# Gathers of the second edge stage made ahead, in the attention, and kept in memory; GpSimd takes part of the products

**Profiler page.** One profiled execution on the slowest core, in us unless ns is written; L12 is line 12 of the kernel. 1 busy time (PEld: TensorE's weight loads), 2 busy tenths in 40 slices (PEclk: granted clock), 3 DMA queues, 4 the chain that ended last, 5 costly groups with the idle time before them and its releaser, 6 DMA issues. The chain is left out here.

```text
span 3166.3 us, 56740 instructions
## 1 busy us (share of the span) xinstructions
PE 2048.2 (65%) x15503; PEld 1458.1 (46%) x15503; DVE 1797.2 (57%) x3851; ACT 1035.1 (33%) x3259; POOL 1488.5 (47%) x1511
## 2 busy tenths in 40 slices
PE   5440000079888898787688779966665565647997
PEld 1330000044444444665544368855555555635665
DVE  7610000055555555576489968878888887575332
ACT  1000000045554554232244310036555555411333
POOL 0877777666776667000000000047777777002554
PEclk8555555578898888888899889989999999858999
DMA  3100000055666556200001155456666666242333
GB/s 141 46 6 6 6 7 6 17 191 190 195 200 195 193 192 172 53 8 18 22 27 34 35 112 112 103 191 205 199 198 199 195 197 183 30 149 81 56 57 47
DMA packets 168660, 338.47 MB, mean 107 GB/s; under 512 B 40824, under 2 KB 103531, under 8 KB 168040
## 3 DMA queue, kind: packets, MB, share of 16 engines
q1 hardware_dynamic: 99944, 197.35, 19.6%
q0 software_dynamic: 68608, 139.81, 18.1%
HBM read 244.06 MB, written 92.96 MB: 106 GB/s over the span
## 5 line engine op out<-in xcount | busy, mean ns | idle before, releaser
L543 POOL DMA_INDIRECT e_g<-y_rows,dst_all x464 | 472.3, 1018 | 653.8 <-POOLq L1359 510.2
L543 POOL DMA_INDIRECT g<-z_rows,dst_all x464 | 441.0, 950 | 196.3 <-issue 131.0
L306 POOL DMA_INDIRECT rec_sorted<-rec_in,row x416 | 418.1, 1005 | 200.3 <-issue 130.7
L1963 ACT ACTIVATE e_ohs<-e_oh,rec 128x64 f32<-128x64 f32 x1392 | 359.3, 335 | 272.4 <-PE bank L2038 158.0
L2032 PE MATMUL bank<-e_prod,e_oh 128*64 128x128 f32 x928 | 197.4, 296 | 255.4 <-DVE e_prod L1994 248.6
L737 PE MATMUL bank<-ident,e_attr 128*32 128x128 f32 x116 | 36.0, 310 | 468.6 <-DVE e_w L686 450.3
L714 DVE TENSOR_TENSOR acc<-acc,bank 128x129 f32 x464 | 134.5, 290 | 303.4 <-PE bank L769 169.1
L682 DVE TENSOR_TENSOR x<-x,z 125x6400 f32<-125x6400 f32 x1 | 6.8, 6826 | 429.3 <-PEq L171 429.3
L769 PE MATMUL bank<-g,oh 128*64 128x129 f32 x1856 | 218.3, 326 | 48.3 <-DVE acc L714 37.5
L651 ACT ACTIVATE g<-g,rec 128x256 f32<-128x256 f32 x464 | 233.6, 504 | 26.1 <-DMA g<-z_rows,dst_all 22.9
L737 PEld LDWEIGHTS bank<-ident,e_attr 128*32 128x32 f32 x116 | 11.2, 96 | 498.2 <-DVE e_w L686 451.0
(11 more groups left out here) (428 smaller groups left out, 5171.7 us busy)
## 6 DMA issues: line engine op xcount, KB each, us to landing
w_rows<-e_wout SPq DMA_DIRECT2D x116, 512.0 KB
e_w<-w_rows SPq DMA_DIRECT2D x116, 512.0 KB
mx_shf<-q_rows SPq DMA_DIRECT2D x192, 125.0 KB, 3.2
ex_w<-in_L_ffn_W SPq DMA_DIRECT2D x16, 512.0 KB, 10.2
rec<-rec_sorted SPq DMA_DIRECT2D x2, 3712.0 KB, 12.1
g<-z_rows,dst_all POOLq DMA_INDIRECT x464
e_g<-y_rows,dst_all POOLq DMA_INDIRECT x464
rec_sorted<-rec_in,row POOLq DMA_INDIRECT x416, 2.1
```

What stands on the lines that cost most here:

```text
L306: nc.gpsimd.indirect_dma_start(out=c.rec_dram, out_offset=bass.IndirectOffsetOnAxis(ap=row[0:n, t:t + 1], axis=0), in_=rec_in[0:n, t, :], ...
L543: nc.gpsimd.indirect_dma_start(out=slots[j % UN], out_offset=None, in_=table, in_offset=bass.IndirectOffsetOnAxis(ap=c.dst_all[:, j:j + 1] ...
L1963: r = nc.scalar.activation(ohs[:, u % 4, d, :], oh[:, u % (2 * OG), :], ACT.Copy, scale=flat(rec, j)[:, R_SH + 1 + d:R_SH + 2 + d])
```

**Timings so far.**

| | us |
|---|---|
| median of 3 runs | 3159.12 |
| lowest, highest | 3149.3, 3171.51 |
| profiled execution's own time | 3168.11 |
| its span | 3166.3 |
| busy in the span: TensorE | 2048.2 (65%) |
| VectorE | 1797.2 (57%) |
| ScalarE | 1035.1 (33%) |
| GpSimd | 1488.5 (47%) |

**Reference program.**

```
xn = _layernorm(x, axis=-1)
x = x + _L1_gnn_ref(xn, edge_attr_8, edge_attr_4, ..., edge_index) + _L1_mix_ref(xn[None], ...)[0]
...
def _L1_gnn_ref(node_hiddens, edge_attr, edge_sh, ..., edge_index):
    ...
    ys = xs @ w1_s * inv
    yv = jnp.einsum('nud,uv->nvd', xv, w1_v) * inv
    src = edge_index[0]
    dst = edge_index[1]
    es = ys[dst]
    ev = yv[dst]
    sh0 = edge_sh[:, :1]
    sh1 = edge_sh[:, 1:]
    m0a = wA * es * sh0
    m0b = wD * jnp.einsum('eud,ed->eu', ev, sh1) * INV_SQRT3
    m1a = wB[:, :, None] * es[:, :, None] * sh1[:, None, :]
    m1b = wC[:, :, None] * ev * sh0[:, :, None]
    mid_s = jnp.concatenate([m0a, m0b], axis=1)
    mid_v = jnp.concatenate([m1a, m1b], axis=1)
    ns = jax.ops.segment_sum(mid_s, src, num_segments=N)
    nv = jax.ops.segment_sum(mid_v, src, num_segments=N)
    ...

def _L1_mix_ref(x, Wqkv, bqkv, Wproj, bproj, temperature):
    ...
    kv_mod = jnp.einsum('bhni,bhnj,bhne->bhije', kn, kn, vN)
    kv = jnp.einsum('bhnd,bhne->bhde', kn, vN)
    y = A * jnp.einsum('bhni,bhnj,bhije->bhne', qn, qn, kv_mod) + ...
    ...
```

**Patch.** The attention makes all node rows in a loop of its own ahead of the rest, and VectorE instead of ScalarE writes them out. Then, while the attention goes on, GpSimd gathers tiles 4 to 15 of each round of 16 (348 of 464) into a new buffer `far` of 16 tiles, which is taken out of memory that other buffers of the attention had had to themselves, and stores them to `g_rows` in batches of 8 tiles; a batch is stored after the third gather of the next one, and a half of `far` is used again when its store has landed. In the second edge stage GpSimd gathers tiles 0 to 3 of each round; SyncE loads the others, 4 tiles at a time. The 6 blocks of vector products are split: GpSimd makes 3 of them for every pair of tiles (`own`), VectorE the other 3 for two tiles in one instruction (`vectors`). Products are made two pairs ahead instead of one, and have 8 slots instead of 4. The zeroing of `bd` moves from GpSimd to VectorE, since `bd` now shares memory with `zt`.

```diff
@@ -45,6 +45,10 @@
 GR = UN // GM
 NB = 8
 ROUNDS = ST // UN
+FAR = UN // 2
+EARLY = ROUNDS * (UN - GM)
+BATCHES = -(-EARLY // FAR)
+SHARED = (0,1,2,3,4,5,6,7,)
 
 
 def each_round(engine, body):
...
@@ -545,6 +552,31 @@
             in_offset=bass.IndirectOffsetOnAxis(ap=c.dst_all[:, j:j + 1], axis=0)).then_inc(s_got[j % UN], 16)
 
 
+def far_count(b):
+    return min(EARLY - b * FAR, FAR)
+
+
+def gather_far(c, pool):
+
+    def store(b):
+        h, n = b % 2, far_count(b)
+        pool.wait_ge(c.s_far[h], (b // 2 * FAR + n) * 16)
+        pool.dma_start(c.g_dram[:, b * FAR:b * FAR + n, :], c.far[:, h * FAR:h * FAR + n, :]).then_inc(c.s_put[h], 16)
+
+    for b in range(BATCHES):
+        if b >= 2:
+            pool.wait_ge(c.s_put[b % 2], b // 2 * 16)
+        for u in range(far_count(b)):
+            e = b * FAR + u
+            j = e // (UN - GM) * UN + GM + e % (UN - GM)
+            c.nc.gpsimd.indirect_dma_start(
+                out=c.far[:, e % UN, :], out_offset=None, in_=c.y_dram,
+                in_offset=bass.IndirectOffsetOnAxis(ap=c.dst_all[:, j:j + 1], axis=0)).then_inc(c.s_far[b % 2], 16)
+            if u == 2 and b:
+                store(b - 1)
+    store(BATCHES - 1)
+
+
 def first_edges(c, acc):
 
 
...
@@ -1474,8 +1510,9 @@
                 nc.gpsimd.memset(mask[at, h, 0:HC], A / N)
                 last = nc.gpsimd.memset(mask[at, h, HC:GW], SC2 / N)
             last.then_inc(s_zero, 1)
-            pool.wait_ge(s_zero, 3)
-            nc.gpsimd.memset(bd[:, :, :, :], 0.0).then_inc(s_zero, 1)
+            for u in range(3):
+                pool.wait_ge(s_yd[u], 16 * ((NT + 2 - u) // 3))
+            gather_far(c, pool)
 
         @block.sync
         def _(sp):
...
@@ -1544,12 +1582,9 @@
 
             def first_products(t):
                 act.wait_ge(s_my, t + 1)
-                if t >= 3:
-                    act.wait_ge(s_yd[t % 3], t // 3 * 16)
-                y3 = BY[0:NP_, :].rearrange("p (k f) -> p k f", k=2)
-                nc.scalar.activation(yr[:, t % 3, :, :], y3[:, :, 0:P], ACT.Copy, scale=MUL ** -0.5)
+                y3 = bank[4 + t % 2][0:NP_, :].rearrange("p (k f) -> p k f", k=2)
                 nc.scalar.activation(c.z[:, t, :].rearrange("p (k f) -> p k f", k=2), y3[:, :, P:2 * P],
-                                     ACT.Copy, scale=MUL ** -0.5).then_inc(s_y, 1)
+                                     ACT.Copy, scale=MUL ** -0.5).then_inc(s_sc, 1)
 
             def square_k(t):
                 act.wait_ge(s_kv, t + 1)
...
@@ -1588,11 +1626,12 @@
 
             load(0)
             load(1)
-            for t in range(STEPS):
+            for t in range(NT):
                 if t + 2 < NT:
                     load(t + 2)
+                first_products(t)
+            for t in range(STEPS):
                 if t < NT:
-                    first_products(t)
                     square_k(t)
                 if 0 <= t - 1 < NT:
                     extend(t - 1)
...
@@ -1648,12 +1687,17 @@
             link(v.tensor_scalar(tq[:, :], tq[:, :], QS * QS, None, ALU.mult))
 
             def turned(t):
-                g = t // 4
-                if t % 4 == 0 and g >= 2:
-                    dve.wait_ge(s_mq, 2 * (g - 1))
                 dve.wait_ge(s_tp, t + 1)
-                v.tensor_copy(zt[:, g % 2, :, t % 4 * NP_:(t % 4 + 1) * NP_],
-                              BT[:, 0:2 * NP_].rearrange("p (k n) -> p k n", k=2)).then_inc(s_zt, 1)
+                v.tensor_copy(zt[:, :, t * NP_:(t + 1) * NP_],
+                              bank[2 + t % 2][:, 0:2 * NP_].rearrange("p (k n) -> p k n", k=2)).then_inc(s_zt, 1)
+
+            def rows_out(t):
+                dve.wait_ge(s_my, t + 1)
+                dve.wait_ge(s_sc, t + 1)
+                if t >= 3:
+                    dve.wait_ge(s_yd[t % 3], t // 3 * 16)
+                y3 = bank[4 + t % 2][0:NP_, :].rearrange("p (k f) -> p k f", k=2)
+                v.tensor_scalar(yr[:, t % 3, :, :], y3[:, :, 0:P], MUL ** -0.5, None, ALU.mult).then_inc(s_y, 1)
 
             def biased(t):
                 dve.wait_ge(s_mkv, t + 1)
@@ -1697,9 +1741,11 @@
                                        in1=qt[:, half, cols], op0=ALU.mult, op1=ALU.mult).then_inc(s_qt, 1)
 
             turned(0)
-            for t in range(STEPS):
+            for t in range(NT):
                 if t + 1 < NT:
                     turned(t + 1)
+                rows_out(t)
+            for t in range(STEPS):
                 if t < NT:
                     biased(t)
                 if 0 <= t - 1 < NT:
@@ -1720,11 +1766,13 @@
             for half in range(2):
                 v.tensor_copy(gs[:, half, :].rearrange("p (h e) -> p h e", h=4), gbd[:, half, :, 0:HC])
                 v.reduce_sum(svec[:, half:half + 1], gbd[:, half, :, HC], X).then_inc(s_g, 1)
+            dve.wait_ge(s_mq, NQ)
+            v.memset(bd_all, 0.0).then_inc(s_bz, 1)
             for half in range(2):
                 dve.wait_ge(s_mt, half + 1)
                 v.transpose(mtt[:, half, :], mt[:, half, :]).then_inc(s_mtt, 1)
             dve.wait_ge(s_mtt, 1)
-            dve.wait_ge(s_zero, 4)
+            dve.wait_ge(s_bz, 1)
             for h in range(4):
                 at = slice(h * HC, (h + 1) * HC)
                 r = v.tensor_copy(bd[at, 0, :, at], mtt[at, 0, :].rearrange("p (s e) -> p s e", e=HC))
@@ -1790,25 +1838,28 @@
 
             def turn(t):
                 pe.wait_ge(s_in, t + 1)
-                if t:
-                    pe.wait_ge(s_zt, t)
+                if t >= 2:
+                    pe.wait_ge(s_zt, t - 1)
                 for k in range(2):
                     lo = k * NP_
-                    r = nc.tensor.transpose(BT[:, lo:lo + NP_], zr[:, t % 3, k * P:(k + 1) * P], c.ident[0:NP_, 0:NP_])
+                    r = nc.tensor.transpose(bank[2 + t % 2][:, lo:lo + NP_], zr[:, t % 3, k * P:(k + 1) * P],
+                                            c.ident[0:NP_, 0:NP_])
                 r.then_inc(s_tp, 1)
 
+            def rows_of(t):
+                pe.wait_ge(s_zt, t + 1)
+                if t >= 2:
+                    pe.wait_ge(s_y, t - 1)
+                for k in range(2):
+                    r = mm(bank[4 + t % 2][0:NP_, k * D:k * D + D], zt[:, k, t * NP_:(t + 1) * NP_], wy[:, k, :],
+                           start=True, stop=True)
+                r.then_inc(s_my, 1)
+
             def inputs(t):
-                pe.wait_ge(s_zt, t + 1)
-                if t:
-                    pe.wait_ge(s_y, t)
-                z = [zt[:, t // 4 % 2, k, t % 4 * NP_:(t % 4 + 1) * NP_] for k in range(2)]
-                for k in range(2):
-                    r = mm(BY[0:NP_, k * D:k * D + D], z[k], wy[:, k, :], start=True, stop=True)
-                r.then_inc(s_my, 1)
                 if t:
                     pe.wait_ge(s_kv, t)
                 for k in range(2):
-                    r = mm(BKV[0:NP_, :], z[k], wqkv[:, k, D:3 * D], start=k == 0, stop=k == 1)
+                    r = mm(BKV[0:NP_, :], zt[:, k, t * NP_:(t + 1) * NP_], wqkv[:, k, D:3 * D], start=k == 0, stop=k == 1)
                 r.then_inc(s_mkv, 1)
 
             def query(j):
...
@@ -1851,9 +1902,12 @@
                 r.then_inc(s_keys, 1)
 
             turn(0)
-            for t in range(STEPS):
+            for t in range(NT):
                 if t + 1 < NT:
                     turn(t + 1)
+                rows_of(t)
+            pe.wait_ge(s_y, NT)
+            for t in range(STEPS):
                 if t < NT:
                     inputs(t)
                 if 0 <= t - 3 < NT:
...
@@ -1941,16 +2004,49 @@
                     k, g_ = u // GM, i * GR + u // GM
                     if not (isinstance(i, int) and i == 0):
                         sp.wait_ge(s_prod, (g_ - GR + 1) * (GM // 2))
+                        if NSH:
+                            sp.sem_inc(c.s_pass, 1)
+                            sp.wait_ge(s_shared, (i - 1) * NSH + of_shared(2 * k + 2))
                     sp.dma_start(w[:, k * GM:(k + 1) * GM, :, :].rearrange("p t b f -> p (t b f)"),
                                  flat(c.w_dram, g_)).then_inc(s_wl[k], 16)
+                    if isinstance(i, int) and i == 0 and k == 1:
+                        for h in range(2):
+                            sp.wait_ge(c.s_put[h], 16 * ((BATCHES + 1 - h) // 2))
+                    if k:
+                        e = i * (UN - GM) + u - GM
+                        sp.dma_start(g[:, k * GM:(k + 1) * GM, :], c.g_dram[:, bass.ds(e, GM), :]).then_inc(s_gl[k], 16)
 
             each_round(sp, load)
             for k in range(GR):
                 sp.wait_ge(s_wl[k], 16 * ROUNDS)
+                sp.wait_ge(s_gl[k], (GM * 16 if k == 0 else 16) * ROUNDS)
 
         @block.gpsimd
         def _(pool):
-            gather_rows(c, pool, c.y_dram, [g[:, u, :] for u in range(UN)], s_prod, 2, s_got)
+            def near(i):
+                if i:
+                    pool.wait_ge(s_prod, (i - 1) * (UN // 2) + GM // 2)
```

(116 more changed lines are left out.)

**Estimate beforehand.** The prediction took GpSimd's row as the longest in both stages, 456 us in an edge stage of 500 us and 582 us in the attention. Sum: 3159 - 116 (edge stage) + 82 (attention) = 3125 us, range 3055 to 3205.

**After the run.** New time over old: 1.0429, so slower.

The kernel takes 3300.86 us (median; 3298.62 to 3305.01) instead of 3156.97 us (the kernel before, now four runs). The ratio is 1.0429, 95% interval 1.0396 to 1.0463: slower. The profiled execution's span is 3299.3 us.

A forecast was written before the change was run, and what follows sets the result against it.

The forecast's parts named there:

- The edge stage falls to 500 us, 116 us gained, as half of the vector products go to GpSimd: Second edge stage: from 616 us to 500 us, with GpSimd at 456 us and VectorE at about 400 us.
- GpSimd's product at 1.3 us with its gap: Second edge stage: each of GpSimd's 232 products takes twice VectorE's time plus a gap, 1.3 us, so 302 us.
- Start of the gathers some 60 us after the attention's start: Attention: gathers wait for all node rows, 40 us for 25 tiles behind some 20 us of weight loading.
- The attention's own work about 545 us: Attention: the rest of its work, about 545 us, hides under GpSimd's row, which ends at 582 us.
- 348 gathers at 1.33 us, 44 stores at a gather's price, 10 us of waits; 82 us lost: Attention: gathers 463 us, stores 59 us; GpSimd ends at 582 us instead of 510, 72 us lost, plus some 10.
- The way to slower, DMA engines full in the attention's last part, 3235 us: Attention's last 200 us: 44 batches each wait 2.5 us more on stores, 110 us; slower by over 1% had 0.26.

**Why the prediction was wrong.**

The main cause of the 4.3% is that GpSimd's added work does not run beside VectorE's as the forecast had it, and that more gathers were moved than the attention can hide. In the edge stage GpSimd's products cost more than they took off VectorE: the stage takes 649 us with them and 553 us with all products on VectorE, 96 us. In the attention GpSimd's 348 gathers and 44 stores outlast all other work by 99 us (2106 to 2204.7 us), so that the stage takes 652 us instead of 515, 137 us more, for the 89 us that the moved gathers alone save in the edge stage (642 to 553 us). 96 + 137 - 89 = 144 us is the measured loss.

- *The edge stage falls to 500 us, 116 us gained, as half of the vector products go to GpSimd.* This step failed, and it is the largest: 649 us, 7 lost. The forecast took half of the 236.9 us of vector products off VectorE, left it about 400 us, and added 44 us to GpSimd's 456 us for all that the two engines cost each other. VectorE was busy 585 us. Its instructions with two inputs in SBUF wait while GpSimd multiplies: the remaining products went from 552 to 1096 ns, the one-hots from 420 to 651, the scalar products from 420 to 489. Against their lengths with VectorE alone at the products that is 170 us of waiting for 128 us of work taken over. The Trainium skill, GPSIMD Engine Reference, § Specifications, names this: GpSimd shares its SBUF interfaces with VectorE, with contention for VectorE instructions that have two SBUF inputs. The trace agrees, down to the adds with one input in PSUM, which stayed at 414 ns.
- *GpSimd's product at 1.3 us with its gap*: it took 1.05 us; this was no error that mattered. GpSimd was not the bound of that stage, it waited 149.6 us for TensorE.
- *Start of the gathers some 60 us after the attention's start*: right, 55 us. *The attention's own work about 545 us*: right, its last matmul ends 546 us after its start.
- *348 gathers at 1.33 us, 44 stores at a gather's price, 10 us of waits; 82 us lost*: the direction was right, the loss was 137 us. A gather took 1.44 us with its gap (396.9 + 102.7 us over 348), 37 us more in all. A store took 0.59 us, not 1.33. The waits for gathers and stores to land were 64 us, not 10; this is the term that was missed most. Why the gathers are long: VectorE's two-input products hold their instruction. In the attention's last part they took 1185 ns with the loads of shifted rows left out, and 966 ns with VectorE's products of those rows left out too. Over all 348 the excess over the 949 ns beside an idle VectorE is 66 us, an estimate from the two means (1140 and 949 ns). That is not the whole 137 us: with loads and products left out GpSimd still ended 32 us behind the last matmul, and the attention took 582 us.
- *The way to slower, DMA engines full in the attention's last part, 3235 us*: they were full, share 1.07, but that was the smaller part. With the loads that fill them left out (share 0.49) the attention was 28 us shorter, not 110.

The run that avoids both losses bears this out: with 232 gathers early, so that they end 100 us before the attention does, and VectorE alone at the products, the kernel takes 3112.93 us, 1.5% less than the kernel before beside it (3164.01 us). The attention is then 39 us longer than before the change and the edge stage 87 us shorter. TensorE's first matmul for the key sums comes 65 us after the attention's start instead of 32, behind the loop that makes all rows ahead; what else is in the 39 us was not separated.

**What to carry to other kernels.**

Work given to GpSimd beside a busy VectorE is not free: count the time of VectorE's instructions with two inputs in SBUF and of GpSimd's products as nearly one row (here 170 to 199 us of GpSimd's 240 came back as waits), and gathers issued beside such instructions at their stretched price (here 1.18 instead of 0.95 us). Work moved ahead into an earlier stage pays only as far as the idle engine's row ends before that stage does, and only until another engine limits the stage that it leaves. With VectorE alone at the products, 348 gathers moved instead of 232 took 2 us off the edge stage (553.0 and 554.9 us) and added 95 us to the attention (649.7 and 554.9 us).

**What the runs showed of the hardware.**

- The hold of one engine by the other works both ways: a VectorE product of 0.55 us took 4.80 us across four products of GpSimd, and a gather's instruction of 0.95 us took up to 1.9 us within a run of four VectorE products. The Trainium skill, DMA: Bandwidth & Descriptors, § SWDGE vs HWDGE vs iDMA, has GpSimd write the descriptors of its transfers into SBUF, state from which a VectorE mode can lock it out; the trace shows the hold for plain fp32 products. The plain stores that GpSimd issued between the gathers kept to 0.58 us (median; longest 0.76), so the hold is seen on the indirect gathers; which part of their instruction is held, no run separates.
- Issuing GpSimd's four gathers of a round one by one between its products removed the holds of 4.8 us but moved the loss to the scalar products and one-hots (170 to 199 us in sum); the stage gained only 17 us.
- TensorE's granted clock in the middle of the edge stage was 0.87 on the mean with the holds (behind the product of 4.80 us TensorE had stood still for 4.86 us), and 1.00, the level of 2.4 GHz, with VectorE alone at the products.
